# Toeplitz tiles read from eight staggered copies of the taps in DRAM, in one run of 640 values a partition

### Which function is being tuned?

```python
q = (msa @ Wq + bq).reshape(B, N, L, H, Hd)          # k, v the same; N = 64, L = 256, H = 8, Hd = 32
scores = einsum('bnihd,bnjhd->bnhij', q, k) / sqrt(Hd) + pb[:, None]
x = msa + softmax(scores) @ v @ Wo + bo              # then LayerNorm over the last axis, gamma, beta
...                                                  # three times, with filters of their own:
k = einsum('ijk,imk->ijmk', hx, hy)[0]               # taps hx, hy: 256 x 64 channels
k_f = rfft2(k, s=(2 * L, 2 * L)) / (2 * L)
y = irfft2(rfft2(x) * k_f)[..., :L, :L]
out = y + x * bias[:, None, None]
```

### What does the change do?

Row p = 16c + r of a tile is now read from copy c of the tap row of this channel and layer: `copies_dram` has eight copies, 1280 values apart, each with the X taps at 0 and the Y taps at 384. One partition's read begins at 16c + r in its copy and runs over 640 values, so that one run holds the X tile's row (0 to 255) and the Y tile's row (384 to 639), with 128 values between them that nothing uses. A DRAM-to-DRAM transfer makes the copies of the next channel right behind each load.

```diff
+COPIES = 8
+PITCH = 1280
...
+    copies_dram = nc.dram_tensor("copies_dram", (N, LAYERS, COPIES, PITCH), fp32, kind="Internal").ap()
...
-        TP = sb("TP", [P, LAYERS, 2, L])
+        TP = sb("TP", [P, LAYERS, PAD + L])
...
+        taps_copied = [sem(f"taps_copied{l}") for l in range(LAYERS)]
...
+        def copy_taps(eng, n, layer):
+
+            eng.dma_start(bass.AP(tensor=copies_dram.tensor,
+                                  offset=copies_dram.offset + (n * LAYERS + layer) * COPIES * PITCH,
+                                  ap=[[PITCH, COPIES], [PAD, 2], [1, PAD]]),
+                          bass.AP(tensor=filters_dram.tensor, offset=filters_dram.offset + n * PAD + layer * P * PAD,
+                                  ap=[[0, COPIES], [HALF * PAD, 2], [1, PAD]])).then_inc(taps_copied[layer], 16)
+
         def load_toeplitz(eng, n, layer):
 
-            src = bass.AP(tensor=filters_dram.tensor, offset=filters_dram.offset + n * PAD + layer * P * PAD,
-                          ap=[[1, P], [HALF * PAD, 2], [1, L]])
-            eng.dma_start(TP[:, layer, :, :], src).then_inc(toep_loaded[layer], 16)
+            eng.wait_ge(taps_copied[layer], 16 * n + 16)
+            src = bass.AP(tensor=copies_dram.tensor,
+                          offset=copies_dram.offset + (n * LAYERS + layer) * COPIES * PITCH,
+                          ap=[[PITCH + P // COPIES, COPIES], [1, P // COPIES], [1, PAD + L]])
+            eng.dma_start(TP[:, layer, :], src).then_inc(toep_loaded[layer], 16)
...
             for layer in range(LAYERS):
+                copy_taps(sp, 0, layer)
+            for layer in range(LAYERS):
                 load_toeplitz(sp, 0, layer)
+                copy_taps(sp, 1, layer)
...
                 load_toeplitz(sp, m, layer)
+                if not is_last(m):
+                    copy_taps(sp, m + 1, layer)
...
-                        plain_product(C_bank[0], src[:, 0, :], src[:, 1, :], TP[:, layer, 0, :], c_done)
+                        plain_product(C_bank[0], src[:, 0, :], src[:, 1, :], TP[:, layer, 0:L], c_done)
...
```

More of the change, by code:

```diff
@@ L522, in conv @@
                     split_product(C_bank[0], XS[:, 0, :], XS[:, 1, :], (X if layer else X1)[:, 1, :],
-                                  TXS[:, layer, :, :], TP[:, layer, 0, :], xs_low, 3 * m + (layer + 1), c_done)
+                                  TXS[:, layer, :, :], TP[:, layer, 0:L], xs_low, 3 * m + (layer + 1), c_done)
                 else:
@@ L528, in conv @@
                     if is_last(m):
-                        plain_product(C_bank[1], U_last[:, 0, :], U_last[:, 1, :], TP[:, layer, 1, :], c_done)
+                        plain_product(C_bank[1], U_last[:, 0, :], U_last[:, 1, :], TP[:, layer, PAD:PAD + L], c_done)
                         return
@@ L532, in conv @@
                     split_product(C_bank[1], US[:, 0, :], US[:, 1, :], U,
-                                  TYS[:, layer, :, :], TP[:, layer, 1, :], u_low, 3 * m + (layer + 1), c_done)
+                                  TYS[:, layer, :, :], TP[:, layer, PAD:PAD + L], u_low, 3 * m + (layer + 1), c_done)
             pair_chunks(18, 19)
@@ L674, in toeplitz_x_high @@
                 act.wait_ge(toep_loaded[layer], 16 * m + 16)
-                nc.scalar.copy(TXS[:, layer, 0, :], TP[:, layer, 0, :]).then_inc(txs_step[layer], 1)
+                nc.scalar.copy(TXS[:, layer, 0, :], TP[:, layer, 0:L]).then_inc(txs_step[layer], 1)
             def x_high(m, layer):
@@ L962, in toeplitz_high @@
                 wait_apart(pool, c_done, 6 * (m - 1) + (2 * layer + 2), pool_idle)
-                nc.gpsimd.tensor_scalar(TYS[:, layer, 0, :], TP[:, layer, 1, :], 1.0, 1.0, ALU.mult, ALU.mult)\
+                nc.gpsimd.tensor_scalar(TYS[:, layer, 0, :], TP[:, layer, PAD:PAD + L], 1.0, 1.0, ALU.mult, ALU.mult)\
                     .then_inc(tys_step[layer], 1)
@@ L969, in toeplitz_x_low @@
                 pool.wait_ge(txs_step[layer], 2 * m + 1)
-                nc.gpsimd.tensor_tensor(TXS[:, layer, 1, :], TP[:, layer, 0, :],
+                nc.gpsimd.tensor_tensor(TXS[:, layer, 1, :], TP[:, layer, 0:L],
                                         TXS[:, layer, 0, :].bitcast(fp32), ALU.subtract).then_inc(txs_step[layer], 1)
@@ L976, in toeplitz_low @@
                 pool.wait_ge(tys_step[layer], 2 * m + 1)
-                nc.gpsimd.tensor_tensor(TYS[:, layer, 1, :], TP[:, layer, 1, :],
+                nc.gpsimd.tensor_tensor(TYS[:, layer, 1, :], TP[:, layer, PAD:PAD + L],
                                         TYS[:, layer, 0, :].bitcast(fp32), ALU.subtract).then_inc(tys_step[layer], 1)
```

### What did one profiled run look like?

How to read it: one execution, slowest core, us unless ns; L and a number is a source line. 1 busy time by engine, 2 the same in 40 slices (tenths; PEclk the granted TensorE clock), 3 DMA queues, 4 the chain that set the end, 5 groups by cost and what they waited for, 6 DMA issues and landing times.

```text
span 1415.3 us, 47950 instructions
## 1 busy us (share of the span) xinstructions
PE 1363.4 (96%) x12489; PEld 1244.0 (88%) x12489; DVE 1203.0 (85%) x4316; ACT 1168.2 (83%) x3710; POOL 1126.2 (80%) x1916
## 2 busy tenths in 40 slices
PE   5868999999999999999999999999999999999997
PEld 2327999999999999999999999999999999999986
DVE  4306899999999999999999999999999999998984
ACT  2457888888898888888888888888888888888882
POOL 0006888888889888988889888988888889888982
PEclk8999999999999999999999999999999999999999
DMA  9997789888988988888988888889888888888873
GB/s 343 416 346 168 162 183 192 177 186 182 186 183 183 185 184 190 173 190 182 188 180 184 183 185 183 182 186 182 192 167 186 179 190 173 189 176 185 176 150 62
DMA packets 185910, 271.94 MB, mean 192 GB/s; under 512 B 23840, under 2 KB 124064, under 8 KB 181792
## 3 DMA queue, kind: packets, MB, share of 16 engines
q1 hardware_dynamic: 185456, 271.08, 85.5%
q10 hardware_dynamic: 432, 0.59, 0.1%
HBM read 119.99 MB, written 17.37 MB: 97 GB/s over the span
## 4 chain that ended last, share of the span: by engine, by line
PE 81%; DMA 6%; SPq 4%; POOL 2%; issue 2%; DVE 2%; ACT 1%; POOLq 0%; DVEq 0%; ACTq 0%
PE C_bank L221 17%; PE T_bank L449 14%; PE C_bank L226 10%; PE S_bank L425 8%; PE A_bank L464 8%; PE A_bank L437 6%; PE C_bank L242 5%; PE A_bank L476 5%; PE A_bank L242 5%; SPq L253 4%; DMA pair_sb<-in_pairT 3%; DMA TP<-filters_dram 2%; POOL PR L988 1%; PE T_bank L380 1%; DMA STACK<-QKS 1%
## 5 line engine op out<-in xcount | busy, mean ns | idle before, releaser
L988 POOL TENSOR_SCALAR PR<-PR,inv_sum 128x256 f32<-128x256 f32 x1024 | 512.0, 517 | 55.4 <-DVE inv_sum L839 51.5
L647 ACT ACTIVATE PR<-PR,neg_max 128x256 f32<-128x256 f32 x1024 | 511.2, 505 | 16.1 <-DVE neg_max L830 11.9
L830 DVE CUSTOM_DVE_ANT_0 PR<-S_bank,PB 128x256 f32<-128x256 f32 x1024 | 381.0, 418 | 80.3 <-PE S_bank L425 74.7
L449 PE MATMUL T_bank<-ident_sb,PR 128*128 128x128 f32 x2048 | 268.0, 273 | 4.9 <-POOL PR L988 2.4
L221 PE MATMUL C_bank<-TXS,XS 128*128 128x256 f32 x1134 | 257.4, 316 | 6.3 <-POOL TXS L970 3.0
L221 PE MATMUL C_bank<-TYS,US 128*128 128x256 f32 x1134 | 250.0, 310 | 1.4 <-ACT U L695 1.1
L449 PEld LDWEIGHTS T_bank<-ident_sb,PR 128*128 128x128 f32 x2048 | 228.0, 140 | 9.0 <-POOL PR L988 7.1
L661 ACT COPY PT<-T_bank 128x512 f32<-128x512 f32 x384 | 213.3, 590 | 23.1 <-PE T_bank L449 22.9
L425 PE MATMUL S_bank<-STACK 128*128 128x256 f32 x1024 | 193.1, 300 | 5.1 <-DMA STACK<-QKS 4.0
L647 ACT ACTIVATION_READ_ACCUMULATOR PR<-PR,neg_max 128x1 f32 x1024 | 197.6, 193 | 0.0
L221 PEld LDWEIGHTS C_bank<-TXS,XS 128*128 128x128 f32 x1134 | 172.7, 190 | 8.6 <-issue 7.5
(11 more groups left out here) (80 smaller groups left out, 2791.4 us busy)
## 6 DMA issues: line engine op xcount, KB each, us to landing
STACK<-QKS SPq DMA_DIRECT2D x1024, 128.0 KB, 2.4
TP<-filters_dram SPq DMA_DIRECT2D x192, 256.0 KB, 5.0
pair_sb<-in_pairT SPq DMA_DIRECT2D x32, 1024.0 KB, 8.9
XT<-in_xT SPq DMA_DIRECT2D x64, 256.0 KB, 5.3
XR<-in_x SPq DMA_DIRECT2D x64, 256.0 KB, 4.6
out<-OUT SPq DMA_DIRECT2D x64, 256.0 KB, 4.8
W<-in_w SPq DMA_DIRECT2D x4, 256.0 KB, 9.8
filters_dram<-taps ACTq DMA_DIRECT2D x3, 192.0 KB, 9.6
```

What stands on the lines that cost most here:

```text
L449: last = nc.tensor.transpose(T_bank[h % 2][:, j * L + b * P:j * L + (b + 1) * P], PR[:, h, b, j * P:(j + 1) * P], ident_sb[:, :])
L647: nc.scalar.activation(PR[:, h, b, :], PR[:, h, b, :], ACT.Exp, bias=neg_max[:, h, b:b + 1], scale=-1.0, accum_out=row_sum[:, h, b:b + 1]) ...
L830: nc.vector.tensor_tensor_reduce(out=PR[:, h, b, :], in0=S_bank[h % 2][:, b * L:(b + 1) * L], in1=PB[:, h, b, :], scale=-1.0, scalar=3.0e3 ...
L988: nc.gpsimd.tensor_scalar(PR[:, h, b, :], PR[:, h, b, :], inv_sum[:, h, b:b + 1], 1.0, ALU.mult, ALU.mult).then_inc(norm_done, 1)
```

### What were the times without the change?

| what | before |
|---|---|
| median of three runs | 1420.3 us (1419.94 to 1421.3) |
| the profiled execution: time / span | 1417.09 us / 1415.3 us |
| busy: PE / DVE / ACT / POOL | 96% / 85% / 83% / 80% |
| granted TensorE clock, mean | 0.99 |
| queue q1, which carries the loop's transfers | 271.08 MB, 85.5% of 16 DMA engines' span |
| chain of waits: PE / DMA / SP's queue / POOL | 81% / 6% / 4% / 2% |
| of that chain, transfers into `TP` | 2% |

### What happened to the run time?

The edit cost 3.9% of the run time.

The changed kernel takes 1474.9 us (median of 4 runs, 1473.0 to 1476.4) against 1420.8 us, a ratio of 1.0387 with a 95% interval of 1.0367 to 1.0408: 54 us slower.

The account below looks back on a forecast made before the run. The prediction took PE to bound the loop, with 5 us at most to win back. From 1420.3 us, less 1 to 3 us of stalls regained, it forecast 1418.5 us, range 1412 to 1425.

Parts of the forecast that it names:

- In the loop the kernel is bound by PE, and a faster transfer can win 5 us at most: Main loop: PE busy all 280.00 us from 460 to 740, losing only 5.0 us from 1020 to 1380 us.
- POOL waits for the tiles and absorbs it: POOL's waits for TP, 88.9 us in 60 waits, are absorbed while PE stays full, as POOL is busy 248.03 of 280 us.
- TP lands in 4 to 5 us and the DMA share falls a little: Loads into TP, now 128 pieces of 2.5 KB, land in 4 to 5 us; DMA share falls a little from 0.89.
- Three more issues near 0.4 us each are 1.2 us in a step in which SP mostly waits: SP's queue gets three more issues a channel, 1.2 us in a step of 20 us in which it mostly waits.
- At the start the first copies cost nothing: Before the first loads at 104.0 us, one more transfer of 3 to 5 us; first reader comes past 137 us: nothing.
- The way to slower that was named: Longer reads and copies land tiles 1 us later, POOL passes on a third in 63 steps: 1441 us; slower, chance 0.18.

### Why was the prediction wrong?

The forecast was 1418.5 us, in a range of 1412 to 1425; the kernel takes 1474.9 us. The main cause is a loop that had only about 1 us to spare in a step of 20 us: the new and longer issues on SP's queue lengthened it by 2.0 us, and the outer dimension of 8 put each load on 8 of the 16 DMA engines, so that no faster landing made up for it. The loop goes from SP's first STACK issue of a step through its list to the load of layer 2's tile (12.19 us before, 14.15 us after), then through that tile's landing, ScalarE's split of it, the copies of K by ScalarE and VectorE, and back to the first STACK issue of the next step. With 16 copies in place of 8, and nothing else changed, the kernel took 1421.5 us, 1.0054 of the kernel before (1.0024 to 1.0083), in place of 1.0387: of the 2.0 us of issue 1.5 us stayed (13.72 us), but the tiles landed in 3.5 us in place of 4.6, each a median.

**In the loop the kernel is bound by PE, and a faster transfer can win 5 us at most.** This holds: no kernel that was run is faster than the one before. But a PE that is busy for 280.00 of 280 us says nothing of how near the next limit is. The loop through SP's list and the landing needed about 19 of 20.0 us (18.9 to 19.2, an estimate from the two traces). It was in SP's timeline, and the prediction did not look for it.

**POOL waits for the tiles and absorbs it.** POOL did wait, 88.9 us in all, and 116.6 us after, but the wait that mattered was ScalarE's: 6.4 us before, 73.4 us after, right ahead of the copy that STACK needs. With ScalarE's split moved behind that copy, the changed kernel took 1438.3 us, a ratio of 1.0149 in place of 1.0387.

**TP lands in 4 to 5 us and the DMA share falls a little.** Both came true, the landing in the median: it took 4.1 to 6.0 us in the chain of waits, median 4.6, and the share is 0.75 in place of 0.89. The share says nothing of lateness, as it is 0.77 and 0.78 in the two kernels whose loads of 640 values use all 16 engines (all three from 460 to 740 us). And the landing was right by luck: a load now uses half of the engines, and without the copies between them the same eight-group loads landed 5.8 to 7.8 us after their issue, with the kernel at 1533.6 us (groups 400 values apart) and 1516.8 us (1296 apart). That the change was less bad than its load alone is in line with the copies' issues keeping the load of layer 1 apart from the fourth group of STACK: with one copy transfer a channel, behind the load of layer 0, the landing was 6.7 us again (median) and the kernel took 1512.1 us. No run isolates this.

**Three more issues near 0.4 us each are 1.2 us in a step in which SP mostly waits.** This is the step that failed. A copy's issue took 0.77 us and, with its gaps, 1.35 us of the loop; every load's issue grew from 0.38 to 0.72 us, which the prediction put at nothing. SP's list without waits went from 14.7 to 20.2 us a step, 5.5 us more where 1.2 us had been allowed. SP did not mostly wait either: 5.3 of 20 us. And the place was not asked for: the copies added to the kernel before cost 16 us (ratio 1.0113), and with one of the three moved out of the loop nothing (0.9995).

**At the start the first copies cost nothing.** Of the right size, though no run isolates it. The first copies held SP for 5.8 us once; the 0.89 us in each of 62 steps, 55 us, account for the whole loss of 54 us.

**The way to slower that was named**, 1441 us by tiles 1 us later through POOL, has a tile that comes late as its cause, but on the wrong path: ScalarE and SP's list in place of POOL. The layer-2 tile did not even take longer from issue to landing, 4.6 us in the median against 5.0 us before; it was issued about 2 us later in the loop.

The Trainium skill states why eight groups mean eight engines: on the page "DMA: Bandwidth & Descriptors", section "Why a DMA increments its semaphore by 16 and not by 1", a transfer is spread over the largest number of engines, up to 16, that divides the slowest dimension of both sides, and the issuing sequencer writes the rest of the semaphore's 16 itself. The traces agree: a load with eight groups has 8 fewer packets of 4 bytes than one with all rows in one dimension or with sixteen groups, and of its own 2560-byte packets most often 8 are under way at once, where with sixteen groups it is 16.

The number of engines has only a small part in the longer issue. A load of 640-value rows takes 0.345 us to issue with all rows in one dimension, 0.61 us with sixteen groups of eight and 0.70 to 0.72 us with eight groups of sixteen. So most of the growth came with splitting the rows over two dimensions at all, and about 0.1 us with eight groups in place of sixteen.

What stays open is the last 0.5% of the sixteen-copy kernel. From the first STACK issue of a step to the load of layer 2's tile it still takes 13.72 us against 12.19, but this is hardly the cause: SP waits 0.8 us a step for QKS, and its queue is 2% of the chain of waits, PE 89%. One VectorE operation, `XS<-X,XS`, took 557 ns there against 498 ns in the kernel before, as it took longer in another kernel whose tiles land early (below). That this is the 0.5% was not tried.

### What carries over to other kernels?

Before adding issues to a queue, write down its list for one step with the gaps, and find what its first issue waits for: a queue that waits 5 us a step can still be part of a loop with 1 us to spare, and a new issue is free or costly by its place (16 us or nothing here, for the same copies). Give a transfer's outermost dimension a multiple of 16, as the one change from 8 to 16 was worth 47 of 54 us here, and count the small packets of the profile to see on how many engines it runs. Fewer and longer pieces are no gain by themselves.

### What did the runs show of the hardware?

- The same bytes cost double the issue time by the shape of the pattern: 128 runs of 640 values issue in 0.345 us as one dimension of 128, in 0.61 us as 16 x 8, and in 0.70 to 0.72 us as 8 x 16; 256 pieces of 1 KB issue in 0.38 us. The Trainium skill, on the page "Perfetto Trace Analysis", section "What "DMA-bound" means", says that large descriptors are what matters where the issuing sequencer is the limit. Here 128 pieces of 2.5 KB in one dimension did issue a little faster than 256 of 1 KB, 0.345 us against 0.38, but with the rows split over two dimensions they took up to 0.72 us: the shape outweighed the size.
- Reading all 128 rows from one tap row in DRAM is not slow: they landed in 4.0 us, and the same runs from eight places 400 or 1296 values apart, on half the engines, in 5.8 to 7.8 us in the chain of waits. The copies had nothing to mend here.
- In the run with all rows from one place the tiles landed sooner and the kernel was still 1.6% slower. Its VectorE was busy for 1240.4 us against 1203.0 us, and one operation on the same shapes took 690 ns where it took 498 ns (VectorE's lines, 300 to 1100 us; the kernel before, then this run):

```profile
L811 DVE TENSOR_TENSOR XS<-X,XS 128x256 fp32r<-128x256 f32 x120 | 59.8, 498 | 0.3
```

```profile
L812 DVE TENSOR_TENSOR XS<-X,XS 128x256 fp32r<-128x256 f32 x118 | 81.4, 690 | 0.3
```

  The tiles land earlier there, so POOL may do its work at another time in the step: its wait for them fell from 88.9 to 35.3 us. The sixteen-copy kernel does not line up with this in size: POOL's wait fell further, to 8.4 us, and the same operation took 557 ns. The Trainium skill, "GPSIMD Engine Reference", section "Specifications", says that GpSimd's SBUF interfaces are shared with VectorE, with contention where a VectorE instruction has two SBUF inputs, as this one has. The rows allow that, but no run tests it.
